# Weight transposes issued beside attention, and the down_w scale moved to the output

**Trace summary.** One profiled execution on the slowest core, in us unless ns is written; L12 is line 12 of the kernel. 1 busy time (PEld: TensorE's weight loads), 2 busy tenths in 40 slices (PEclk: granted clock), 3 DMA queues, 4 the chain that ended last, 5 costly groups with the idle time before them and its releaser, 6 DMA issues.

```text
span 9330.1 us, 77188 instructions; the slowest of 8 cores (9291.3 to 9330.1 us)
## 1 busy us (share of the span) xinstructions
PE 5233.9 (56%) x25265; PEld 2424.0 (26%) x25265; DVE 1435.9 (15%) x2514; ACT 1057.5 (11%) x1243; POOL 77.7 (1%) x147
## 2 busy tenths in 40 slices
PE   4321015666666666620000388877888688868888
PEld 1101003333333343210000133333333233333333
DVE  2500000011111111021000312122120322121210
ACT  0000003333333331110000000000000000000000
POOL 1000000000000000000000000000000000000000
PEclk7556557888777887865555699988999799979999
DMA  7589994122222226676555233332224133323334
GB/s 131 111 115 114 110 108 52 43 75 59 73 72 58 72 68 128 135 164 134 124 124 131 72 104 104 114 103 88 102 100 144 64 104 104 124 75 109 103 105 135
DMA packets 1145014, 945.71 MB, mean 101 GB/s; under 512 B 790136, under 2 KB 1003192, under 8 KB 1138368
## 3 DMA queue, kind: packets, MB, share of 16 engines
q1 hardware_dynamic: 982272, 705.85, 26.7%
q0 software_dynamic: 32944, 151.01, 13.2%
q10 hardware_dynamic: 129424, 83.91, 3.2%
HBM read 839.97 MB, written 251.67 MB: 117 GB/s over the span
## 4 chain that ended last, share of the span: by engine, by line
PE 44%; DMA 27%; DVE 10%; another core or an unknown queue 8%; issue 5%; ACT 4%; SPq 1%; DVEq 1%; ACTq 0%; POOL 0%; POOLq 0%
PE PS L933 12%; PE PS L940 10%; PE PS L986 9%; DMA A<-down_w 4%; DMA A<-wg_bf 3%; ACT A L630 3%; DMA A<-wu_bf 3%; DMA A<-wd_bf 3%; PE PS L596 3%; DMA wgT<-A 3%; DMA wuT<-A 3%; PE PS L573 3%; DMA R<-wmod 2%; PE PS L644 2%
## 5 line engine op out<-in xcount | busy, mean ns | idle before, releaser
L933 PE MATMUL PS<-A 128*128 128x512 bf16 x4096 | 1113.4, 434 | 3.1 <-DMA A<-wgT 3.0
L986 PE MATMUL PS<-R,A 128*128 128x512 bf16 x4096 | 922.2, 388 | 58.7 <-DMA A<-wdT 38.7
L596 PE MATMUL PS<-R,A 128*128 128x512 bf16 x2048 | 509.3, 415 | 766.1 <-DMA A<-wqkv_bf 766.1
L940 PE MATMUL PS<-A 128*128 128x512 bf16 x4096 | 925.8, 379 | 0.0
L630 ACT ACTIVATE A<-PS,cexp 128x1024 bf16<-128x1024 f32 x512 | 616.7, 1205 | 605.5 <-PE PS L621 566.7
L621 PE MATMUL PS<-A 128*128 128x512 bf16 x1024 | 372.7, 473 | 541.6 <-DVE R L654 319.8
L766 PE MATMUL PS<-ident,A 128*128 128x128 bf16 x32 | 4.3, 301 | 1153.3 <-DVE A L753 1152.1
L933 PEld LDWEIGHTS PS<-A 128*128 128x128 bf16 x4096 | 424.7, 109 | 640.5 <-issue 325.5
L986 PEld LDWEIGHTS PS<-R,A 128*128 128x128 bf16 x4096 | 405.7, 100 | 572.5 <-issue 118.4
L940 PEld LDWEIGHTS PS<-A 128*128 128x128 bf16 x4096 | 400.8, 98 | 483.3
L596 PEld LDWEIGHTS PS<-R,A 128*128 128x128 bf16 x2048 | 213.0, 105 | 1058.2 <-issue 860.0
(11 more groups left out here) (121 smaller groups left out, 2519.7 us busy)
## 6 DMA issues: line engine op xcount, KB each, us to landing
A<-wgT SPq DMA_DIRECT2D x256, 512.0 KB, 3.6
A<-wuT SPq DMA_DIRECT2D x256, 512.0 KB, 4.4
A<-wdT SPq DMA_DIRECT2D x128, 1024.0 KB, 5.9
A<-down_w SPq DMA_DIRECT2D x256, 256.0 KB, 2.8
R<-wmod POOLq DMA_DIRECT2D x96, 512.0 KB, 6.5
wg_bf<-gate_w POOLq DMA_DIRECT2D x16, 2048.0 KB, 97.6
wu_bf<-up_w POOLq DMA_DIRECT2D x16, 2048.0 KB, 97.1
wd_bf<-A SPq DMA_DIRECT2D x256, 128.0 KB, 1.8
```

Source lines behind the costliest of these rows:

```text
L596: e.matmul(o, l, r, start=s, stop=p), "pe")
L933: e.matmul(o, l, r, start=s, stop=p), "pe")
L940: e.matmul(o, l, r, start=s, stop=p), "pe")
L986: e.matmul(o, l, r, start=s, stop=p), "pe")
```

**Old kernel.**

| | us |
|---|---|
| timed, median of 2 runs | 9757.31 (9572.73 to 9941.89) |
| profiled execution, its own time | 9331.62 |
| span of its slowest core | 9330.1 (cores 9291.3 to 9330.1) |
| TensorE matmul busy | 5233.9 (56%) |
| VectorE busy | 1435.9 (15%) |
| ScalarE busy | 1057.5 (11%) |

**Task.**

```python
mod = (_silu(L0_c) @ L0_wmod).reshape(L0_c.shape[0], 6, 1, -1)
sa, ca, ga, sb, cb, gb = (mod[:, 0], mod[:, 1], mod[:, 2], mod[:, 3], mod[:, 4], mod[:, 5])
ga = (2 * (ga >= 0) - 1) * jnp.maximum(jnp.abs(ga), 0.25)
gb = (2 * (gb >= 0) - 1) * jnp.maximum(jnp.abs(gb), 0.25)
h = _layernorm(x, axis=-1) * (1 + ca) + sa
x = x + ga * _L0_attn_ref(h, L0_attn_w_qkv, L0_attn_w_out)
h = _layernorm(x, axis=-1) * (1 + cb) + sb
x = x + gb * _L0_ffn_ref(h, L0_ffn_gate_w, L0_ffn_up_w, L0_ffn_down_w, L0_ffn_router_w1, L0_ffn_router_w2)
...
# in _L0_ffn_ref:
gate_out = jax.nn.silu(x_flat @ gate_w.T)
up_out = x_flat @ up_w.T
block_mask = jnp.repeat(mask, BLOCK_SIZE, axis=1)
hidden = gate_out * up_out * block_mask
out = hidden @ down_w.T
```

**Modification.**

`down_w` is cast to bf16 by DMAs on the POOL queue, like the other weights and between `gate_w` and `up_w`; the 256 pieces through VectorE are gone, and `gb` multiplies the FFN's output where it leaves PSUM. The transposing steps are emitted between the heads: twelve gate and up steps after each head from the third on, sixteen down steps after each head from the thirteenth on. Nothing in SP's program waits for a head, so these steps are held back only by the casts that they read and by the step before. The casts of `w_qkv` are cut from 6 pieces into 12 and reordered, and two waits for the gate columns are added. The core of the diff:

```diff
-    cast_qkv_t = [None] * 6
+    cast_qkv_t = [None] * 12
...
+    def cast_half(hh):
+        cast_qkv_t[hh] = b.dma("gp", wqkv_bf[:, hh * 512:(hh + 1) * 512],
+                               wqkv_h[:, hh * 512:(hh + 1) * 512])
...
-            for ch in (0, 2):
-                cast_qkv_t[ch] = b.dma(
-                    "gp", wqkv_bf[:, ch * 1024:(ch + 1) * 1024],
-                    wqkv_h[:, ch * 1024:(ch + 1) * 1024])
+            cast_half(0)
+            cast_half(4)
...
+            cast_half(8)
...
-    for ch in (1, 3, 5):
-        cast_qkv_t[ch] = b.dma("gp", wqkv_bf[:, ch * 1024:(ch + 1) * 1024],
-                               wqkv_h[:, ch * 1024:(ch + 1) * 1024])
+    for ch_half in (1, 5, 9, 2, 6, 10, 3, 7, 11):
+        cast_half(ch_half)
     cast_wout_t = [b.dma("gp", wout_bf[:, ch * 1024:(ch + 1) * 1024],
                          wout_h[:, ch * 1024:(ch + 1) * 1024]) for ch in range(2)]
 
     cast_t = {}
-    for name, src, dst in (("wg", wg_h, wg_bf), ("wu", wu_h, wu_bf)):
-        for ch in range(16):
-            cast_t[(name, ch)] = b.dma("gp", dst[ch * 512:(ch + 1) * 512, :],
-                                       src[ch * 512:(ch + 1) * 512, :])
...
+    for ch in range(16):
+        cast_t[("wg", ch)] = b.dma("gp", wg_bf[ch * 512:(ch + 1) * 512, :],
+                                   wg_h[ch * 512:(ch + 1) * 512, :])
+    for ch in range(8):
+        cast_t[("wd", ch)] = b.dma("gp", wd_bf[ch * 256:(ch + 1) * 256, :],
+                                   wd_h[ch * 256:(ch + 1) * 256, :])
+    for ch in range(16):
+        cast_t[("wu", ch)] = b.dma("gp", wu_bf[ch * 512:(ch + 1) * 512, :],
+                                   wu_h[ch * 512:(ch + 1) * 512, :])
...
+    def gu_prep_step(s):
+        name = "wg" if s < 64 else "wu"
+        dcq, qu = (s % 64) // 4, s % 4
...
+        need_ch = ((qu + 1) * 2048 - 1) // 512
+        b.wait_toks("sp", [cast_t[(name, ch)] for ch in range(need_ch + 1)])
+        b.wait_tok("sp", prep_last[0])
+        t_tp = b.dma("sp", prep_buf,
+                     src_bf[qu * 2048:(qu + 1) * 2048,
+                            dcq * 128:(dcq + 1) * 128],
+                     transpose=True)
+        b.wait_tok("sp", t_tp)
...
+        prep_last[0] = b.dma("sp", dst, src_ap)
...
     if phases >= 2:
-        wdf_k = 0
+        gu_k = 0
+        wd_k = 0
         for h in range(H):
             emit_head(h)
             if h >= 2:
-                while wdf_k < min(256, (h - 1) * 20):
-                    wdf_step(wdf_k)
-                    wdf_k += 1
...
+                while gu_k < min(128, (h - 1) * 12):
+                    gu_prep_step(gu_k)
+                    gu_k += 1
+            if h >= 12:
+                while wd_k < min(NB, (h - 11) * 16):
+                    wd_prep_step(wd_k)
+                    wd_k += 1
...
         t_attn_dve = b.cnt["dve"]
-        emit_preps()
...
-                    t_ev = b.op("act", lambda e, s=bank(bkd):
-                                e.activation(dout_tile, s, AF.Copy), "act")
...
+                    t_ev = b.op("act", lambda e, s=bank(bkd),
+                                sc=gb_cols[:, dc:dc + 1]:
+                                e.activation(dout_tile, s, AF.Copy, scale=sc),
+                                "act")
```

More of the change, by code:

```diff
@@ L453, in build_nc @@
                 b.wait_toks("sp", toks_ga)
-                b.dma("sp", ga_cols, vec_scr[0:1, :].rearrange(
+                t_gacols = b.dma("sp", ga_cols, vec_scr[0:1, :].rearrange(
                     "a (k p) -> (a p) k", p=128), slow_ok=True)
@@ L473, in build_nc @@
         if idx == 87:
-            cast_qkv_t[4] = b.dma("gp", wqkv_bf[:, 4 * 1024:5 * 1024],
-                                  wqkv_h[:, 4 * 1024:5 * 1024])
+            cast_half(8)
     toks_gb = gagb_post(1, t_bounce_pe)
@@ L488, in build_nc @@
     cast_t = {}
-    for name, src, dst in (("wg", wg_h, wg_bf), ("wu", wu_h, wu_bf)):
-        for ch in range(16):
-            cast_t[(name, ch)] = b.dma("gp", dst[ch * 512:(ch + 1) * 512, :],
-                                       src[ch * 512:(ch + 1) * 512, :])
-    wdf_out_t = [0] * 256
-    wdf_ts_t = [0] * 256
+    for ch in range(16):
[7 more added lines that the diff above has]
+                                   wu_h[ch * 512:(ch + 1) * 512, :])
     wgT_v = wgT_h.rearrange("(ic p dc) j -> ic p dc j", ic=NB, p=128)
@@ L498, in build_nc @@
     wdT_v = wdT_h.rearrange("(g c p s) j -> g c p s j", g=4, c=NB, p=128)
[L500 to L549, removed]
@@ L553, in build_nc, with wd_prep_step @@
     prep_wd_toks = []
+    prep_last = [0]
+    def gu_prep_step(s):
+        name = "wg" if s < 64 else "wu"
+        dcq, qu = (s % 64) // 4, s % 4
+        src_bf = wg_bf if s < 64 else wu_bf
+        dstv = wgT_v if s < 64 else wuT_v
+        need_ch = ((qu + 1) * 2048 - 1) // 512
[6 more added lines that the diff above has]
+        b.wait_tok("sp", t_tp)
+        dst = dstv[qu * 16:(qu + 1) * 16, :, dcq, :].transpose([1, 0, 2])
+        src_ap = prep_buf.rearrange("p (ic j) -> p ic j", ic=16)
+        prep_last[0] = b.dma("sp", dst, src_ap)
+        prep_gu_toks.append(prep_last[0])
+        prep_t[name] = prep_last[0]
+    def wd_prep_step(cq):
+        if cq == 0:
+            b.wait_toks("sp", [cast_t[("wd", ch)] for ch in range(8)])
+        b.wait_tok("sp", prep_last[0])
+        t_tp = b.dma("sp", prep_buf, wd_bf[:, cq * 128:(cq + 1) * 128],
+                     transpose=True)
+        b.wait_tok("sp", t_tp)
+        dst = wdT_v[:, cq, :, :, :].transpose([1, 0, 2, 3])
+        src_ap = prep_buf.rearrange("p (g s j) -> p g s j", g=4, s=4)
+        prep_last[0] = b.dma("sp", dst, src_ap)
+        prep_wd_toks.append(prep_last[0])
+        prep_t["wd"] = prep_last[0]
     def emit_head(h):
@@ L559, in emit_head @@
             src = wqkv_bf[:, cols0:cols0 + 256].rearrange("(dc p) j -> p dc j", p=128)
-            b.wait_tok("act", cast_qkv_t[4 + (cols0 - 4096) // 1024])
+            b.wait_tok("act", cast_qkv_t[cols0 // 512])
             b.wait("act", "pe", b.cnt["pe"] if grp > 0 else t_h_done_pe)
@@ L582, in emit_head @@
             src = wqkv_bf[:, col0:col0 + 128].rearrange("(dc p) j -> p dc j", p=128)
-            b.wait_tok("act", cast_qkv_t[col0 // 1024])
+            b.wait_tok("act", cast_qkv_t[col0 // 512])
             b.wait("act", "pe", b.cnt["pe"] if h > 0 else t_h_done_pe)
@@ L661, in build_nc @@
             if h >= 2:
-                while wdf_k < min(256, (h - 1) * 20):
-                    wdf_step(wdf_k)
-                    wdf_k += 1
-        while wdf_k < 256:
-            wdf_step(wdf_k)
-            wdf_k += 1
+                while gu_k < min(128, (h - 1) * 12):
[5 more added lines that the diff above has]
+                    wd_k += 1
+        while gu_k < 128:
+            gu_prep_step(gu_k)
+            gu_k += 1
+        while wd_k < NB:
+            wd_prep_step(wd_k)
+            wd_k += 1
         t_attn_dve = b.cnt["dve"]
-        emit_preps()
     if phases >= 3:
@@ L700, in build_nc @@
                 b.wait("act", "pe", t_tr_prev)
+                b.wait_tok("act", t_gacols)
                 t_ev = b.op("act", lambda e, s=bank(bk), sc=ga_cols[:, dc:dc + 1]:
@@ L995, in build_nc @@
                     b.wait("act", "pe", t_tr_prev2)
-                    t_ev = b.op("act", lambda e, s=bank(bkd):
-                                e.activation(dout_tile, s, AF.Copy), "act")
+                    if s_ == 0 and g == 0 and sub == 0:
+                        b.wait_tok("act", t_gbcols)
+                    t_ev = b.op("act", lambda e, s=bank(bkd),
+                                sc=gb_cols[:, dc:dc + 1]:
+                                e.activation(dout_tile, s, AF.Copy, scale=sc),
+                                "act")
                     b.bank_read_done("act", bkd)
```

**Effect.** The edit saved 8.7% of the run time.

| | before | after |
|---|---|---|
| timed, median us | 9626.32 (10 runs, 9322.85 to 9941.89) | 8746.98 (13 runs, 8543.74 to 9259.91) |
| ratio after to before | | 0.913, 95% interval 0.906 to 0.920 |
| profiled execution, own time | 9331.62 | 8551.57 |
| span of its slowest core | 9330.1 | 8550.0 |

The change makes the kernel 8.7% faster.

A forecast was written before the change was run, and what follows sets the result against it. Serial SP transposes were taken to hold up the router while TensorE idles; 950 + 165 - 310 - 50 = 755 us off 9332 gives about 8575 us profiled. Timed runs lie above that: 8750 us, range 8450 to 9020.

The forecast's parts named there:

- the overlap: Between second layer norm and router: transposing steps run beside attention, so the 950 us gap nearly vanishes.
- The scaling of `down_w` on VectorE: In TensorE's 42 waits for the normalization: scaling leaves VectorE, so about 165 of 300 us goes.
- The third cast: Before attention: down_w has as many bytes as up_w, so casts end and attention starts about 310 us later.
- Contention of the transposes with the weight loads: During attention: transposes running beside the heads' weight loads cost 50 us.
- The strongest objection on record: During attention: transposes slow each of 40 weight loads by 20 us, 800 us return, about 9600 us; slower by over 2%: 0.02.

**Why the prediction was right.**

The forecast was 8750 us (8450 to 9020), faster; the timed median is 8747 us. That closeness is luck: the step from 8575 us for the profiled execution to 8750 for the median adds 175 us, where the prediction had just read that timed runs lie 240 to 610 us above, and 195 us was measured. The fair test is the profiled execution, where 8575 us was forecast and 8552 us measured, 755 us off against 780. The four terms were 950 and 165 us gained, 310 and 50 us lost; each came out within 20 us, though the reason given for the 310 covers only the place where this kernel issues that cast:

- The main cause is the overlap. The 192 transposing steps for the FFN weights, some 1680 us in a row on the SP queue, formerly began only when attention was nearly over; TensorE idled 1152 us before its first router transpose, and idles 192 us there now. The gap between the second layer norm and the router load fell from 958 to 17 us, 941 us against the 950 forecast. With the steps alone put back behind attention, all other parts of the change kept, the span was 9527.6 us: 978 us above the kernel after, and even 198 us above the kernel before. The last step's write is now issued at 3486 us, some 260 us before attention ends, so this chain no longer sets any start.
- The scaling of `down_w` on VectorE was forecast to give 165 us: TensorE's 42 waits for the normalization of heads 2 to 15 fell from 300.4 to 135.2 us, 165.2 us. In VectorE's program the next head's normalization had stood behind 20 pieces of `down_w`, and VectorE waited 923 us for the loads of those pieces during these heads (kernel before; total us, times, longest us):

```profile
DVE A L514 <- DMA A<-down_w: 922.8, 243, 5.2
```

- The third cast, that of `down_w`, was forecast to make attention start 310 us later; head 2 starts 293 us later. With the cast held until head 5 it started at 1603.6 us (1608.5 before the change), and head 6 then waited 250 us for a weight load: shown, not only argued. The argument was incomplete in one point. It took the cost for that of the bytes, the time of as many bytes of `up_w` (16 pieces of 19.5 us), to be paid wherever the cast stands; but with the cast issued one piece per head, after that head's loads, heads 2 to 15 took about 5 us longer and the kernel 8251.5 us, 299 us less than the kernel after. What costs is a weight load due while casts are in flight.
- Contention of the transposes with the weight loads was forecast at 50 us. With the steps beside attention heads 2 to 15 take 54 us longer as the median of the eight cores. On the slowest core it is 64 us: 41 us are waits for the 35 loads, 1.2 us each, and 25 us are longer matmuls, which another core with the same transposes doesn't have (1250 against 1276 us).
- The strongest objection on record, that the transposes might slow each weight load by 20 us, did not come true: each step waits for the one before it, and beside these steps a load took about a microsecond longer, where casts had held one up by 535 us.

Cutting the `w_qkv` cast finer bought nothing here: head 0's scores began at 807 us, but TensorE then waited 535 and 388 us for head 1's two loads, so head 2 gained none of it. Even with the `down_w` cast out of the way head 2 started at 1604 to 1606 us, against 1608.5 before the change.

**What to carry to other kernels.**

When a serial chain of transfers blocks a stage, price it by the wait that it ends last at, here the 958 us between layer norm and router, and not by its own 1680 us; then see whether the engine queue that issues it is held by a wait that its data don't need. The Trainium skill, page "Perfetto Trace Analysis", section "Optimization Strategy", says that a kernel whose most-contended engine changes from stage to stage may gain from interleaving the stages; this case agrees, with 978 us between the kernels with and without it. Put bulk transfers where no small load is due, or look at the size of their packets, since these go with what a load beside them loses: the same cast cost 293 us ahead of attention and about 5 us when issued in pieces inside the heads.

**What the runs showed of the hardware.**

A 512 KB weight load that holds TensorE for about 5 us in a quiet stretch (142.7 us over 28 waits, without the transposes beside attention) held it for 535 us among the casts of another queue. These were issued every 19 us or more and took a median of 98 us (`gate_w`) or 184 us (`down_w`) to land, so that several were in flight; yet the load landed at 1408.9 us, with casts issued until 1726 us: it is slowed and not shut out.

What goes with the slowing is the size of the casts' packets. Head 0's first query weight load, of the same size, landed in 32 us, though casts were in flight then too: those of `w_qkv` and `w_out`, which write column slices. The queues during these two loads of the kernel after, first 708.7 to 740.8 us and then 874.2 to 1408.9 us (q0 the casts, q10 the load; packets, MB, share of 16 engines):

```profile
q0 software_dynamic: 3101, 3.15, 86.6%
q10 hardware_dynamic: 2064, 0.52, 12.1%
```

```profile
q0 software_dynamic: 2208, 57.64, 98.5%
q10 hardware_dynamic: 2064, 0.52, 0.5%
```

The load's packets are about 250 bytes both times; the casts' are 1.0 KB beside the fast load and 26 KB beside the slow one. While the load's 2064 packets passed, 3101 of the small and 2208 of the large cast packets did. The Trainium skill, page "DMA: Bandwidth & Descriptors", section "Queues, rings and completion order", says that each DMA engine takes turns between its queues packet by packet; the second pair of counts is near that, the first is half as many again. An estimate from the same rows: a cast packet held an engine for 3.8 us in the slow stretch (535 us, 16 engines at 98.5%, 2208 packets) and 0.14 us in the fast one; 129 load packets for each engine, each behind one cast packet, come to about 490 and 18 us of the 535 and 32 measured. No run changed the packets alone, so this is argued from two stretches of one trace and not shown by an edit.

SP itself was held as well: the first transposing instruction, issued among the casts, occupied SP for 250 us, where the later ones take about 2 us (SP's timeline of the kernel after):

```profile
962.55 249.56 SPq L84 DMA_TRANSPOSE A<-wg_bf  x1
1510.51 0.36 SPq L89 DMA_DIRECT2D wgT<-A  x1
1812.67 1.81 SPq L84 DMA_TRANSPOSE A<-wg_bf  x1
```

The second of the 192 steps was issued at 1813 us, when the last cast piece had been issued 86 us before; the early start of the first was worth nothing.
